# Four row buffers, own rows first, four transpose banks in both norms, and a residual added by identity products, in a transformer layer on 8 cores

### What is the reference?

```python
x = x + attn(layernorm(x), Wq, Wk, Wv, Wo)       # x: [1, 8192, 4096] f32; 32 heads, 8 KV heads, window of 512 back
x = x + ffn(layernorm(x), qw_gate, qw_up, qw_down, scales, zeros)
...
def dequant(q, s, z):                            # one s and one z for each group of 128 inputs
    return ((q.astype(s.dtype) - z) * s)
def ffn(x, ...):                                 # 4096 -> 11008 -> 4096
    h = silu(x @ Wg.T) * (x @ Wu.T)
    return h @ Wd.T
```

### Which lines change?

- The tile order of the first norm becomes own rows first, then the halo; the tiles go through four row buffers instead of two (the last two tiles use only two of them), and K and V step `c` now takes the token chunks in the order 1, 2, 0. The weight loads start after the first normalized tile instead of the second.
- Each quarter of a tile's transposes has a PSUM bank of its own (four, before two). VectorE copies one quarter of a first-norm tile and ScalarE three (before two each). The V transposes have one bank instead of two. After the last tile of each group of four the next tile's statistics come behind the copies.
- The second norm also has four banks. The first dequantization moves from ahead of its tile 0 to ahead of its tile 4, and a square root of a constant, whose result is not used, is put before the stage on ScalarE.
- In round 0 of the down products the residual is loaded untransposed (`xr`), and TensorE adds it in PSUM as eight products with the identity for each of the 32 output tiles; VectorE then copies the sum instead of adding.

```diff
+def row_buf(t):
+
+    return (t % 4, t // 4 + 1) if t < 10 else (t % 2, 4)
+
+
+def row_of(t):
+
+    return HALO + t * 128 if t < 8 else (t - 8) * 128
+
+
+def first_token(c):
+
+    return (c + 1) % 3 * 512
...
+    x0st += [sb(f"x0st{i + 2}", [128, H], F32, OFF_R + i * 16 * KB) for i in range(2)]
...
+    xr = [sb(f"xr{i}", [128, TOK], BF16, OFF_C + 4 * KB + i * 4 * KB) for i in range(2)]
...
     with psum("ptr0", [128, 1024], BF16) as a0, psum("ptr1", [128, 1024], BF16) as a1, \
+            psum("ptr2", [128, 1024], BF16) as a2, psum("ptr3", [128, 1024], BF16) as a3, \
             psum("pkv0", [128, 512], F32) as b0, psum("pkv1", [128, 512], F32) as b1, \
-            psum("pkv2", [128, 512], F32) as b2, \
-            psum("pvt0", [128, 1024], BF16) as c0, psum("pvt1", [128, 1024], BF16) as c1:
-        ptr = [a0, a1]
+            psum("pkv2", [128, 512], F32) as b2, psum("pvt", [128, 1024], BF16) as pvt:
+        ptr = [a0, a1, a2, a3]
...
-    with psum("pol", [128, 1024], F32) as a0, psum("ptn0", [128, 1024], BF16) as b0, \
-            psum("ptn1", [128, 1024], BF16) as b1:
-        ptn = [b0, b1]
+    with psum("ptl0", [128, 1024], BF16) as a0, psum("ptl1", [128, 1024], BF16) as a1, \
+            psum("ptn0", [128, 1024], BF16) as b0, psum("ptn1", [128, 1024], BF16) as b1, \
+            psum("ptn2", [128, 1024], BF16) as b2, psum("ptn3", [128, 1024], BF16) as b3:
+        ptn = [[b0, b1, b2, b3]] * 7 + [[b0, b1, a0, a1]]
...
-        if t < 4:
-            return xh3[:, 8 * q:8 * q + 8, t * 128:(t + 1) * 128]
-        return xo3[:, 8 * q:8 * q + 8, (t - 4) * 128:(t - 3) * 128]
+        if t >= 8:
+            return xh3[:, 8 * q:8 * q + 8, (t - 8) * 128:(t - 7) * 128]
+        return xo3[:, 8 * q:8 * q + 8, t * 128:(t + 1) * 128]
...
         for t in range(12):
-            if t >= 2:
-                sync.wait_ge(a_n, t - 1)
-            sync.dma_start(x0st[t % 2][:], x0s[t * 128:(t + 1) * 128, :]).then_inc(x_ld[t % 2], 16)
-            if t == 2:
+            b = row_buf(t)[0]
+            if t >= 4:
+                sync.wait_ge(a_n, t - 3 if t < 10 else t - 1)
+            sync.dma_start(x0st[b][:], x0s[row_of(t):row_of(t) + 128, :]).then_inc(x_ld[b], 16)
+            if t == 3:
...
     def row_transposes(tensor, t):
         tensor.wait_ge(a_n, t + 1)
         for q in range(4):
-            k = 2 * t + q // 2
-            if k >= 1:
-                tensor.wait_ge(v_t if q % 2 == 0 else a_t, k)
+            if t >= 1 and q == 0:
+                tensor.wait_ge(v_t, t)
+            elif t >= 1:
+                tensor.wait_ge(a_t, 3 * (t - 1) + q)
             for i in range(8):
                 ht = 8 * q + i
-                mm = tensor.transpose(ptr[q % 2][:, i * 128:(i + 1) * 128],
+                mm = tensor.transpose(ptr[q][:, i * 128:(i + 1) * 128],
                                       xnst[t % 2][:, ht * 128:(ht + 1) * 128], ident[:])
...
-        tensor.wait_ge(v_t, 8 * (c + 1))
-        tensor.wait_ge(a_t, 8 * (c + 1))
+        tensor.wait_ge(v_t, 4 * (c + 1))
+        tensor.wait_ge(a_t, 12 * (c + 1))
...
     def x1_transposes(tensor, tt):
         for q in range(4):
             tensor.wait_ge(a_n2 if q < 2 else v_n2, tt + 1)
-            k = 2 * tt + q // 2
-            if k >= 1:
-                tensor.wait_ge(v_t2 if q % 2 == 0 else a_t2, k)
+            if tt == 7 and q >= 2:
+                tensor.wait_ge(v_o, 64)
+            elif tt >= 1:
+                tensor.wait_ge(v_t2 if q % 2 == 0 else a_t2, 2 * (tt - 1) + q // 2 + 1)
             for i in range(8):
                 ht = 8 * q + i
-                mm = tensor.transpose(ptn[q % 2][:, i * 128:(i + 1) * 128],
+                mm = tensor.transpose(ptn[tt][q][:, i * 128:(i + 1) * 128],
...
-                    tensor.wait_ge(v_o, 52)
+                    tensor.wait_ge(v_o, 54)
...
-                                           start=(k == 0), stop=(k == PT[r] - 1))
+                                           start=(k == 0), stop=(r > 0 and k == PT[r] - 1))
+                if r == 0 and c == 1:
+                    tensor.wait_ge(xr_ld[m % 2], (m // 2 + 1) * 16)
+                    for tt in range(8):
+                        mm = tensor.matmul(pst[:, tt * 128:(tt + 1) * 128],
+                                           xr[m % 2][:, tt * 128:(tt + 1) * 128], ident[:],
+                                           start=False, stop=(tt % 4 == 3))
                 mm.then_inc(t_w, 1)
...
     def row_evict(vector, t):
-        for q in (0, 2):
-            vector.wait_ge(t_t, 4 * t + q + 1)
-            vector.tensor_copy(xn_dst(t, q), eight(ptr[0])).then_inc(v_t, 1)
+        vector.wait_ge(t_t, 4 * t + 1)
+        vector.tensor_copy(xn_dst(t, 0), eight(ptr[0])).then_inc(v_t, 1)
...
-                if i + 1 < 12:
+                if i + 1 < 12 and i % 4 != 3:
                     row_stats(vector, i + 1)
                 row_evict(vector, i)
+                if i + 1 < 12 and i % 4 == 3:
+                    row_stats(vector, i + 1)
                 if i + 1 < 12:
                     row_scale(vector, i + 1)
...
-        dequantize(vector, 0)
         for tt in range(8):
+            if tt == 4:
+                dequantize(vector, 0)
             x1_evict(vector, 56 + tt)
...
-                    vector.wait_ge(yi_ld[m % 2], (m // 2 + 1) * 16)
+                    if r >= 1:
+                        vector.wait_ge(yi_ld[m % 2], ((m - NHT) // 2 + 1) * 16)
                     if m >= 2:
                         vector.wait_ge(y_st[m % 2], (m // 2) * 16)
                     if tile < 2:
                         vector.wait_ge(v_h, P0[r] + PT[r])
                     vector.wait_ge(t_w, n - NB + 1)
-                    vector.tensor_tensor(yo[m % 2][:], pp[tile % 4][:],
-                                         yib[m % 2][:] if r == 0 else yi[m % 2][:],
-                                         ALU.add).then_inc(v_y, 1)
+                    if r == 0:
+                        vector.tensor_copy(yo[m % 2][:], pp[tile % 4][:]).then_inc(v_y, 1)
+                    else:
+                        vector.tensor_tensor(yo[m % 2][:], pp[tile % 4][:], yi[m % 2][:],
+                                             ALU.add).then_inc(v_y, 1)
...
+                if i + 1 < 12 and i % 4 != 3:
                     row_root(scalar, i + 1)
-                for q in (1, 3):
+                for q in (1, 2, 3):
                     scalar.wait_ge(t_t, 4 * i + q + 1)
-                    scalar.activation(xn_dst(i, q), eight(ptr[1]), AF.Copy).then_inc(a_t, 1)
+                    scalar.activation(xn_dst(i, q), eight(ptr[q]), AF.Copy).then_inc(a_t, 1)
+                if i + 1 < 12 and i % 4 == 3:
+                    row_root(scalar, i + 1)
                 if i + 1 < 12:
                     row_normalize(scalar, i + 1)
...
+        scalar.wait_ge(v_at, 64)
+        scalar.activation(root0[:], c_zero[:], AF.Sqrt, bias=c_eps[:]).then_inc(a_sq, 1)
         scalar.wait_ge(x_st, 56 * 16)
...
-                        scalar.dma_start_transpose(
-                            yib[m % 2].ap().unsqueeze(1),
-                            scr_x1[:, tile * 128:(tile + 1) * 128]).then_inc(yi_ld[m % 2], 16)
+                        scalar.dma_start(
+                            xr[m % 2].ap().rearrange("p (t h) -> p t h", h=128),
+                            scr_x1.rearrange("(t p) h -> p t h", p=128)[
+                                :, :, tile * 128:(tile + 1) * 128]).then_inc(xr_ld[m % 2], 16)
...
-        gpsimd.wait_ge(a_n, 2)
+        gpsimd.wait_ge(a_n, 1)
```

More of the change, by code:

```diff
@@ L140, in build_program @@
     c_zero = sb("c_zero", [128, 1], F32, OFF_M + 256)
+    root0 = sb("root0", [128, 1], F32, OFF_M + 1120)
     c_eps = sb("c_eps", [128, 1], F32, OFF_M + 1088)
@@ L182, in build_program @@
     yi = [sb(f"yi{i}", [128, TOK], F32, OFF_C + 4 * KB + i * 4 * KB) for i in range(2)]
-    yib = [sb(f"yib{i}", [128, TOK], BF16, OFF_C + 4 * KB + i * 4 * KB) for i in range(2)]
+    xr = [sb(f"xr{i}", [128, TOK], BF16, OFF_C + 4 * KB + i * 4 * KB) for i in range(2)]
     sil = [sb(f"sil{i}", [128, TOK], F32, OFF_SL + 64 * KB + i * 4 * KB) for i in range(2)]
@@ L191, in build_program @@
     with psum("ptr0", [128, 1024], BF16) as a0, psum("ptr1", [128, 1024], BF16) as a1, \
+            psum("ptr2", [128, 1024], BF16) as a2, psum("ptr3", [128, 1024], BF16) as a3, \
             psum("pkv0", [128, 512], F32) as b0, psum("pkv1", [128, 512], F32) as b1, \
-            psum("pkv2", [128, 512], F32) as b2, \
-            psum("pvt0", [128, 1024], BF16) as c0, psum("pvt1", [128, 1024], BF16) as c1:
-        ptr = [a0, a1]
+            psum("pkv2", [128, 512], F32) as b2, psum("pvt", [128, 1024], BF16) as pvt:
+        ptr = [a0, a1, a2, a3]
         pkv = [b0, b1, b2]
-        pvt = [c0, c1]
     with psum("pq0", [128, 512], F32) as a0, psum("pq1", [128, 512], F32) as a1, \
@@ L208, in build_program @@
         po = [a0, a1, a2, a3, a4, a5, a6, a7]
```

(42 more changed lines are left out.)

### What does the profiler show before the change?

One profiled execution on the slowest core, in us unless ns is written; L12 is line 12 of the kernel. 1 busy time (PEld: TensorE's weight loads), 2 busy tenths in 40 slices (PEclk: granted clock), 3 DMA queues, 4 the chain that ended last, 5 costly groups with the idle time before them and its releaser, 6 DMA issues.

```text
span 5281.5 us, 65364 instructions; the slowest of 8 cores (5268.5 to 5281.5 us)
## 1 busy us (share of the span) xinstructions
PE 5135.9 (97%) x25504; PEld 2396.6 (45%) x25504; DVE 3335.7 (63%) x2868; ACT 610.9 (12%) x1026; POOL 42.6 (1%) x84
## 2 busy tenths in 40 slices
PE   4999999998998999999999999999999999999999
PEld 2444555544444444444444444444444444444444
DVE  5322777763213876667677776667667777667686
ACT  4100555542002000000000000000000000000000
POOL 0000000000000000000000000000000000000000
PEclk7999999999999999999999999999999999999999
DMA  6323222223663544454577754455457774454597
GB/s 203 73 48 74 46 45 48 49 57 65 143 137 107 185 164 159 159 170 162 170 216 223 221 169 159 159 168 163 161 175 233 240 246 165 160 170 162 184 303 256
DMA packets 192782, 818.19 MB, mean 155 GB/s; under 512 B 51552, under 2 KB 68064, under 8 KB 115936
## 3 DMA queue, kind: packets, MB, share of 16 engines
q1 hardware_dynamic: 124128, 637.82, 36.6%
q0 software_dynamic: 11520, 83.89, 9.0%
q10 hardware_dynamic: 56832, 92.29, 5.5%
HBM read 830.70 MB, written 58.72 MB: 168 GB/s over the span
## 4 chain that ended last, share of the span: by engine, by line
PE 92%; DVE 2%; issue 2%; ACT 2%; DMA 1%; ACTq 0%; DVEq 0%; SPq 0%; POOLq 0%
PE pp L602 45%; PE pp L621 22%; PE po L549 6%; PE pq L416 6%; PE pkv L391 6%; PE pr L458 1%; PE pr L449 1%; PE ps L431 1%; DVE nmx L822 1%; PE po L564 1%; DMA x0st<-x0s 1%; ACT pT L932 1%; DVE bst L634 1%; ACT probs L924 0%; DMA w<-w_in 0%
## 5 line engine op out<-in xcount | busy, mean ns | idle before, releaser
L602 PE MATMUL pp<-x2nT,wb 128*128 128x512 bf16 x10976 | 2369.5, 379 | 0.0
L602 PEld LDWEIGHTS pp<-x2nT,wb 128*128 128x128 bf16 x10976 | 1073.9, 98 | 1295.1 <-issue 0.4
L621 PE MATMUL pp<-hT,wb 128*128 128x512 bf16 x5504 | 1188.4, 379 | 0.0
L781 DVE TENSOR_TENSOR wb<-qf,szg 128x2048 bf16<-128x2048 f32 x344 | 788.5, 2292 | 312.8 <-PE pp L602 280.6
L621 PEld LDWEIGHTS pp<-hT,wb 128*128 128x128 bf16 x5504 | 538.6, 98 | 649.4
L773 DVE TENSOR_TENSOR qf<-qw,szg 128x2048 f32<-128x2048 int32 x344 | 785.5, 2283 | 8.1 <-DMA qw<-qgu_in 8.1
L416 PE MATMUL pq<-xo,w 128*128 128x512 bf16 x2048 | 515.3, 379 | 0.0
L964 ACT ACTIVATE sil<-pp,c_zero 128x1024 f32<-128x1024 f32 x86 | 95.9, 1115 | 3136.4 <-PE pp L602 3136.3
L781 DVE TENSOR_TENSOR wb<-qf,szd 128x2048 bf16<-128x2048 f32 (+2 forms) x224 | 399.6, 1796 | 47.1 <-DVE qf L773 32.9
L773 DVE TENSOR_TENSOR qf<-qw,szd 128x2048 f32<-128x2048 int32 (+2 forms) x224 | 397.7, 1787 | 0.0
L549 PE MATMUL po<-w,attnT 128*128 128x512 bf16 x1600 | 348.1, 381 | 6.2 <-DMA w<-w_in 6.2
(11 more groups left out here) (74 smaller groups left out, 1884.1 us busy)
## 6 DMA issues: line engine op xcount, KB each, us to landing
qw<-qgu_in SPq DMA_DIRECT2D x344, 1024.0 KB, 5.3
qw<-qd_in SPq DMA_DIRECT2D x160, 1024.0 KB, 8.0
w<-w_in POOLq DMA_DIRECT2D x76, 1024.0 KB, 8.2
scr_y<-yo ACTq DMA_DIRECT2D x64, 512.0 KB, 6.6
yi<-scr_y ACTq DMA_DIRECT2D x64, 512.0 KB, 7.7
x0st<-x0s SPq DMA_DIRECT2D x12, 2048.0 KB, 9.1
szg<-szgu_in SPq DMA_DIRECT2D x86, 256.0 KB, 2.7
y_t<-yo ACTq DMA_DIRECT2D x32, 512.0 KB, 9.1
```

Of the source, the lines that this page charges most:

```text
L602: mm = tensor.matmul(pst[:, hf * 512:(hf + 1) * 512], wb[n % NB][:, k * 128:(k + 1) * 128], x2nT[:, kk * TOK + hf * 512:kk * TOK + (hf + 1 ...
L621: mm = tensor.matmul(pst[:, hf * 512:(hf + 1) * 512], wb[n % NB][:, (k - k0) * 128:(k - k0 + 1) * 128], hT[:, k * TOK + hf * 512:k * TOK + ...
L781: op = vector.tensor_tensor(cv(wb[n % NB], a, b), cv(qf[n % NQ], a, b), s_bc, ALU.mult)
```

### How long did it take before?

| | before |
|---|---|
| median of 3 runs | 5281.44 us (5280.03 to 5285.81) |
| the profiled execution | 5283.17 us |
| span of its slowest core (core 7) | 5281.5 us; the cores 5268.5 to 5281.5 |
| TensorE busy (PE) | 5135.9 us, 97% of the span |
| VectorE busy (DVE) | 3335.7 us, 63% |
| ScalarE busy (ACT) | 610.9 us, 12% |
| chain that ended last | PE 92%; DVE 2%; issue 2%; ACT 2%; DMA 1% |

### Faster or slower?

The kernel needs nearly the same time, 0.44% less.

The change is faster: its time is 0.9956 of the time before (95% interval 0.9947 to 0.9965), about 5258 us beside 5281.4 us, some 23 us less; the shortest executions are 5252.64 and 5279.12 us, 26.5 us apart. Both kernels also have executions, 5330 us and longer, in which the cores of one die or both ran at a lower clock, and these figures leave them out. The forecast was 5253 us.

The account below looks back on a forecast made before the run. TensorE was taken to bound the kernel nearly everywhere. From 5281.4 us, first norm -26, second norm -22 and identity products +20 gave 5253 us, 8 times in 10 between 5238 and 5269.

Parts of the forecast that it names:

- What bounds the kernel: Whole kernel: TensorE sets the end nearly everywhere, so only its idle or slow stretches shorten; added products are paid in full.
- The second norm, forecast 22 us: Second norm: moved dequantization ends a wait of about 8 us, four banks shorten the steps; 22 us saved.
- a wait at the last tile: Second norm: an allowance for a wait remaining at the last tile, after which 22 us are saved.
- the floor of a step: Second norm: 6.92 us of products and four quarters of 0.61 make 9.4 us, against 12.2 before; 2.8 saved a step.
- The identity products, forecast 20 us: Round 0 down products: 256 identity products, at 0.61 us for eight transposes of the same shape, add 20 us.
- leaving out the DMAs returned nothing: Round 0 down products: TensorE's digits are nines there, so the dropped transposing DMAs return nothing.
- The first norm, forecast 26 us: First norm: with four buffers loads run ahead; gapless from about 142 us instead of 168.35, so 26 us saved.
- ScalarE's loop: First norm: next limit, 6.9 us a tile, estimated 10 with hand-overs and K and V steps, for each of eleven tiles.
- the 142 that it used: First norm: gapless start from a first tile at about 24 us, eleven of 10 us, and 5 for the last copies.
- The sum: Whole kernel: 5281.4 - 26 - 22 + 20 = 5253 us.
- The way to the other side: Memory-bound loads keep the first norm's pace, identity products cost +40, new residual waits 5: about 5304 us; slower 0.03.

### Why was the prediction right, with three terms off that cancelled?

The main cause of the gain is the second norm, with its four PSUM banks and the later first dequantization: from the first product of the output projection's last 512 columns to the first gate and up product behind the norm the stage fell from 110.0 to 81.5 us on one core that ran undisturbed, 28 us. The new first norm saved 12 to 15 us, the identity products cost 14, and the sum is 28.6 us on that core (start of its last product) and 23 us (0.44%) in the time of the slowest.

- **What bounds the kernel.** That TensorE sets the end and that idle time in the two norms can be gained was right: every stretch behind them kept its length (the down products of rounds 1 and 2 stayed at 441.8 and 303.7 us), and the only one that grew is the one with more products.

- **The second norm, forecast 22 us, measured 28.** Both mechanisms were right: a first tile that waits for VectorE, which waits for gate weights, and then steps of some 12 us, a step being 32 products of the output projection and the transposes of one tile. With two banks alone put back the stage took 103.5 us instead of 81.5: quarter 2 of the transposes waited 1.94 us in each of six steps for VectorE's copy of quarter 0, and products ran longer behind the gaps (granted clock 0.93 instead of 1.00). With the dequantization alone put back ahead of the first tile, VectorE waited 7.54 us for gate weights and the stage took 6.5 us more in the median of the cores. Two sizes were off. The terms named, 8 us for the first tile and 2.8 for each of six or seven steps, make 25 to 28 us, and 3 to 6 us were taken off for a wait at the last tile; that cost did not come, since the end of the stage, from the last step on, went from 12.8 to 12.0 us. And the floor of a step was put too high, at 9.4 us, 6.92 of products and four quarters of 0.61: it is 8.69. The 0.61 us runs from the start of the first to the end of the last of eight transposes, and so holds the whole time of the last one (seven starts 56 ns apart and 219 ns for the last make 0.61); 32 in one go take 1.78 us from start to start, 56 ns each and not 76. (The six steps before averaged 11.9 us; the 12.2 of the forecast came from three of them.)

- **The identity products, forecast 20 us, measured 13.9.** The same misreading, here in a cost: 256 products at 54 ns instead of 76. With the transposing DMAs alone put back the stretch returned from 455.7 to 441.8 us, and the gate and up stretch behind it took 884.2 us against 884.7. So, as forecast, leaving out the DMAs returned nothing: TensorE had no gap in that stretch with them. By the stages this part of the change makes the kernel slower by 14 us. The time of the slowest core did not show it (5256 to 5259 us with the DMAs, about 5255 with the products), since in the profiled execution of the kernel with the DMAs six cores lost 17 to 20 us at a granted clock of 0.81 earlier, in code that both kernels share; its two undisturbed cores were 16 us shorter than the same two of the change.

- **The first norm, forecast 26 us, measured 12 to 15.** This is the step that failed most. With the whole old first norm put back the kernel took 5265 to 5268 us, beside about 5255. Two things were missed. First, where it started from: 168.35 us, the begin of gapless work, was that of the slowest core; on the eight cores the last row transpose lay anywhere from 158.4 to 166.7 us, and the change brought them all to 145 to 149 us. On one core the begin of gapless work went from 161.75 to 146.97 us, 14.8 us. Second, the loads: the forecast let ScalarE's loop, at an estimated 10 us a tile, set the pace throughout. The pace was right (on that core the transposes of the first four tiles start 8.75 us apart, those of the fifth to the twelfth 10.4 us apart on average, at 68.9 to 141.9 us), but between them the fifth tile, due about 59 us, came 10 us late. VectorE waited 6.5 us of these for its load, which took 34.5 us, and the sixth tile's took 35.7, beside 10.6 for the first tile's. The DMA engines were full from 20 to 80 us (shares of 0.99 to 1.02) with other row tiles, the position table and three weight slices, all let go early. The rest of the 10 us is the fifth tile's statistics, which the change puts behind the copies of the fourth. (The forecast's terms also add up to 139 us, not to the 142 that it used.) With the ring alone put back to two buffers work was gapless from 159.5 us and the kernel took 8 to 9 us more, so the ring carries most of this gain. The tile order, the banks, the split of the copies and the earlier weight loads were not put back one by one, and spreading the weight loads was not tried: that they slowed the row tiles is read from the trace alone.

- **The sum.** Terms of -26, -22 and +20 gave -28; those measured on undisturbed cores are about -14, -28 and +14. The second and the third each came out 6 us better than forecast and the first 12 us worse. That these cancelled is luck.

- **The way to the other side.** The forecast's way to a slower kernel, 5304 us, asked for a first norm bound by its loads and for identity products at twice the price. The loads did fill the DMA engines, but for 60 us only; the products were cheaper than forecast.

### What carries over to other kernels?

Price a short instruction on a busy engine from a long unbroken run of it, start to start, not from a short row's start to its end. Read where a stage begins and ends from several cores before taking it from the profiled one, which is the slowest. More buffers bring loads forward, and all of them at once: count what else starts in the same stretch.

### What did the runs show of the hardware?

In some executions a pair of neighbouring cores ran the gapless K and V products behind the first norm at a granted clock of 0.81, between TensorE's two levels of 1.2 and 2.4 GHz, while the other pair of the same die held 1.00. By the Q projection it had cost such a core some 15 to 20 us in five of the profiled executions (460.1 against 441.5 us in one), where the clock was 1.00 again by 260 us. In the profiled execution of the change, where it lasted to past 300 us, it cost 26 to 29 us (469.4 and 472.2 against 443.5 us). The profiled executions of all kernels with the new first norm, or most of it, show it there on at least one pair, one of them on three, and those of the two with the old first norm on none. So what the new first norm saves is given back in such executions; what sets the clock to 0.81, and whether the new first norm raises the chance of it, stays open. It isn't bound to that place: in the profiled execution of the change cores 0 and 1 lost 17 us in the last down products as well (320.7 us against 303.7, with a granted clock of 0.84 from 5150 to 5250 us). The page "TensorE: Matmul & The Clock Gate" of the Trainium skill (Part 1) names a peak-current limiter that takes a whole die to 13/16 of its clock, 0.81 by division. The level agrees with these rows. That it takes a whole die does not: in all of these executions there was a die of which one pair ran at 0.81 and the other at 1.00.

VectorE needed the same 1224 ns for a plain copy of a 128x1024 float32 tile out of PSUM as for the sum with a second operand that it replaces: moving the addition to TensorE freed nothing there.
